# The gate side of a feed-forward on centred rows, multiplied by the inverse deviation behind its product

### What does this kernel compute?

```python
def _layer_norm(x, g, b):
    m = jnp.mean(x, axis=-1, keepdims=True)
    v = jnp.mean(jnp.square(x - m), axis=-1, keepdims=True)
    return (x - m) * jax.lax.rsqrt(v + EPS) * g + b

def _geglu_ff(x, w1, b1, w2, b2):
    h = x @ w1 + b1                       # 160 -> 1280
    a, gate = jnp.split(h, 2, axis=-1)    # 640 value, 640 gate columns
    return a * jax.nn.gelu(gate, approximate=False) @ w2 + b2

x = _geglu_ff(_layer_norm(x, ln3_g, ln3_b), ff_w1, ff_b1, ff_w2, ff_b2) + x
```

### What was edited?

The third layer norm's centred rows are transposed as soon as they are centred. On their way out of PSUM they get the gain, and a 129th column of the same tile holds the offset `b`. The gate tiles are products with these 129 columns: 128 of them still lack the inverse deviation of their token, and the 129th is the offset's product. The inverse deviation is spread over partitions by a transpose of a broadcast column. VectorE multiplies the gate tiles by it and adds the 129th column to the bias `b1`, and Gelu reads the result from SBUF. The value tiles stay on the scaled rows, whose transposes now stand between the two gate tiles' products. The product of the last bias moves from behind the feed-forward's tiles to the wait for the layer norm (and its bank from 4 to 0), the products of zeros there go from ten to four, and the copy of the residual rows goes behind `ntail`.

```diff
+GATE = TOK + 1
-WARM_UP, WARM_KEYS, WARM_TURNS, WARM_AFTER_A2 = 6, 2, 4, 10
+WARM_UP, WARM_KEYS, WARM_TURNS, WARM_AFTER_A2 = 6, 2, 4, 4
...
-        ((3, 6), [("LT", 2), ("LTT", 2)]), ((1, 2, 5, 7), [("F", n) for n in range(4)]), ((4,), [("F2",)]),
+        ((3, 6, 7), [("CT",), ("CTT",), ("R",)]), ((3, 6), [("LT", 2), ("LTT", 2)]), ((1, 2, 5, 7), [("F", n) for n in range(4)]), ((0,), [("F2",)]),
...
 # TensorE
+            def turn_centred():
+                free("CT")
+                free("CTT")
+                pe.wait_ge(centred, 5)
+                nc.tensor.transpose(bank("CTT")[:, 0:TOK], z[:, 2, MAIN:], ident).then_inc(*fills("CTT"))
+                pe.wait_ge(centred, 6)
+                nc.tensor.transpose(bank("CT")[:, 0:TOK], z[:, 2, 0:MAIN], ident).then_inc(*fills("CT"))
+
+            def spread_rstd():
+                free("R")
+                pe.wait_ge(rstd_done, 3)
+                nc.tensor.transpose(bank("R")[:, 0:TOK], rstd[:, 2, :].broadcast_to([128, TOK]), ident).then_inc(*fills("R"))
+
+            def gate_tails():
...
+                for m in range(3):
+                    for n in range(2):
+                        if m < TEN_TILES[n][1]:
+                            nc.tensor.matmul(bank("F", n)[:, m * GATE:m * GATE + GATE], tails_ff[row_group(n), m * 128:m * 128 + 128], ctail[row_group(n), :],
+                                             start=(m == 0), stop=False)
+
+            def gate_mains(n):
+                pe.wait_ge(*is_drained("CT"))
...
+                    done = nc.tensor.matmul(bank("F", n)[:, m * GATE:m * GATE + GATE], w1[:, WFF, col:col + 128], cT[:, :], start=False, stop=(m == count - 1))
+                done.then_inc(*fills("F", n))
+
+            def turn_scaled():
...
+            def value_tails():
+                pe.wait_ge(*is_drained("LTT", 2))
...
             pe.wait_ge(*is_drained("AV", 2, 0))
+            free("F2")
+            products(bank("F2")[:, 0:DIM], [(ones[:, :], bias[:, 3 * DIM:4 * DIM])], True, False)
             warm(WARM_AFTER_A2, place[("AV", 2, 0)][0])
-            turn_normalised(2)
-            ten_tails(WFF, 2, "F", tails_ff)
-            for n in range(len(TEN_TILES)):
+            turn_centred()
+            spread_rstd()
+            gate_tails()
+            gate_mains(0)
+            turn_scaled()
+            gate_mains(1)
+            value_tails()
+            for n in (2, 3):
                 ten_mains(WFF, 2, "F", n, FB)
             pe.wait_ge(ld_w2, 16)
-            free("F2")
-            products(bank("F2")[:, 0:DIM], [(ones[:, :], bias[:, 3 * DIM:4 * DIM])], True, False)
...
 # ScalarE
+            act.wait_ge(*is_filled("CTT"))
+            nc.scalar.activation(ctail[:, 0:TOK], bank("CTT")[:, 0:TOK], ACT.Copy, scale=ln_g[:, 5:6]).then_inc(*drains("CTT"))
+            act.wait_ge(*is_filled("CT"))
+            nc.scalar.activation(cT[:, 0:TOK], bank("CT")[:, 0:TOK], ACT.Copy, scale=ln_g[:, 4:5]).then_inc(*drains("CT"))
+            act.wait_ge(*is_filled("R"))
+            nc.scalar.activation(rstd_row[:, :], bank("R")[:, 0:TOK], ACT.Copy).then_inc(*drains("R"))
             normalised(2)
             for c in range(FB):
                 n, at = ten_place(c)
-                act.wait_ge(*is_filled("F", n))
-                nc.scalar.activation(gate[:, c, :], bank("F", n)[:, at * TOK:at * TOK + TOK], ACT.Gelu, bias=b1[:, FB + c:FB + c + 1]).then_inc(gate_done, 1)
+                if at == 0:
+                    act.wait_ge(gate_scaled, n + 1)
+                    act.wait_ge(gate_biased, n + 1)
+                nc.scalar.activation(gate[:, c, :], gate_in[:, c, :], ACT.Gelu, bias=gate_bias[:, c:c + 1]).then_inc(gate_done, 1)
...
 # VectorE
-                nc.vector.tensor_copy(xb[:, k + 1, :], x).then_inc(*drains("OUT", k))
+                if k < 2:
+                    nc.vector.tensor_copy(xb[:, k + 1, :], x).then_inc(*drains("OUT", k))
+            def gate_inputs(n):
+                first, count = TEN_TILES[n]
+                hidden = bank("F", n)[:, 0:count * GATE].rearrange("p (m t) -> p m t", t=GATE)
+                dve.wait_ge(*is_drained("R"))
+                dve.wait_ge(*is_filled("F", n))
+                nc.vector.tensor_tensor(gate_in[:, first:first + count, :], hidden[:, :, 0:TOK],
+                                        rstd_row[:, :].unsqueeze(1).broadcast_to([128, count, TOK]), ALU.mult).then_inc(gate_scaled, 1)
+                nc.vector.tensor_tensor(gate_bias[:, first:first + count].unsqueeze(2), hidden[:, :, TOK:GATE],
+                                        b1[:, FB + first:FB + first + count].unsqueeze(2), ALU.add).then_inc(gate_biased, 1)
...
             normalise(2)
             normalised_tail(2)
+            nc.vector.tensor_copy(xb[:, 3, :], bank("OUT", 2)[:, 0:DIM]).then_inc(*drains("OUT", 2))
+            gate_inputs(0)
+            gate_inputs(1)
...
 # GpSimd, between the first layer norm and the self-attention
+            pool.wait_ge(ld_vectors, 16)
+            nc.gpsimd.tensor_copy(ctail[:, TOK:GATE], ln_b[:, 5:6]).then_inc(b_columns, 1)
+            nc.gpsimd.tensor_copy(cT[:, TOK:GATE], ln_b[:, 4:5]).then_inc(b_columns, 1)
```

More of the change, by code:

```diff
@@ L150, in two_layers @@
         oT = sb("oT", [128, MB, TOK])
+        cT, ctail = sb("cT", [128, GATE]), sb("ctail", [128, GATE])
+        rstd_row = sb("rstd_row", [128, TOK])
+        gate_bias, gate_in = sb("gate_bias", [128, FB]), sb("gate_in", [128, FB, TOK])
         gate, gated = qT[:, 0:FB, :], qT[:, FB:2 * FB, :]
@@ L173, in two_layers @@
         stats_done, centred, rstd_done, z_done = sem("stats_done"), sem("centred"), sem("rstd_done"), sem("z_done")
+        b_columns, gate_scaled, gate_biased = (sem(n) for n in ("b_columns", "gate_scaled", "gate_biased"))
         gate_done, gated_done, y_done, stored = (sem(n) for n in ("gate_done", "gated_done", "y_done", "stored"))
@@ new lines, in spread_rstd @@
+            def spread_rstd():
[3 more added lines that the diff above has]
+            def gate_tails():
+                pe.wait_ge(b_columns, 2)
+                pe.wait_ge(*is_drained("CTT"))
+                pe.wait_ge(ld_tail[WFF], 16 * TAIL_LOADS[WFF])
+                for n in range(2):
+                    free("F", n)
+                for m in range(3):
+                    for n in range(2):
+                        if m < TEN_TILES[n][1]:
+                            nc.tensor.matmul(bank("F", n)[:, m * GATE:m * GATE + GATE], tails_ff[row_group(n), m * 128:m * 128 + 128], ctail[row_group(n), :],
+                                             start=(m == 0), stop=False)
@@ new lines, in gate_mains @@
+            def gate_mains(n):
+                pe.wait_ge(*is_drained("CT"))
+                pe.wait_ge(ld_w1[WFF], 16)
+                first, count = TEN_TILES[n]
+                for m in range(count):
+                    col = 128 * (first + m + FB)
+                    done = nc.tensor.matmul(bank("F", n)[:, m * GATE:m * GATE + GATE], w1[:, WFF, col:col + 128], cT[:, :], start=False, stop=(m == count - 1))
+                done.then_inc(*fills("F", n))
+            def turn_scaled():
+                free("LT", 2)
+                free("LTT", 2)
+                pe.wait_ge(z_done, 5)
+                nc.tensor.transpose(bank("LTT", 2)[:, 0:TOK], scaled[:, 2, MAIN:], ident).then_inc(*fills("LTT", 2))
+                pe.wait_ge(z_done, 6)
+                nc.tensor.transpose(bank("LT", 2)[:, 0:TOK], scaled[:, 2, 0:MAIN], ident).then_inc(*fills("LT", 2))
@@ new lines, in value_tails @@
+            def value_tails():
+                pe.wait_ge(*is_drained("LTT", 2))
+                for n in (2, 3):
+                    free("F", n)
+                for m in range(3):
+                    for n in (2, 3):
+                        if m < TEN_TILES[n][1]:
+                            nc.tensor.matmul(bank("F", n)[:, m * TOK:m * TOK + TOK], tails_ff[row_group(n), m * 128:m * 128 + 128], ntail[row_group(n), :],
+                                             start=(m == 0), stop=False)
```

### Where does the old version spend its time?

How to read it: one execution, slowest core, us unless ns; L and a number is a source line. 1 busy time by engine, 2 the same in 40 slices (tenths; PEclk the granted TensorE clock), 3 DMA queues, 4 the chain that set the end, 5 groups by cost and what they waited for, 6 DMA issues and landing times.

```text
span 76.0 us, 1731 instructions; the slowest of 8 cores (75.5 to 76.0 us)
## 1 busy us (share of the span) xinstructions
PE 68.5 (90%) x646; PEld 58.5 (77%) x646; DVE 33.1 (44%) x95; ACT 34.4 (45%) x141; POOL 15.4 (20%) x23
## 2 busy tenths in 40 slices
PE   4999969997979999997899997999989998989970
PEld 4989559976969998565899995998346997978950
DVE  2002897803820367989300065249557000380350
ACT  0602399620041339899037004127998637411700
POOL 7990000000200002559400020000553300020000
PEclk9999999999999999999999999999999999999999
DMA  0988999999899998998700000000000000000001
GB/s 0 250 104 239 262 305 279 314 307 327 249 293 333 295 316 258 255 190 328 234 0 9 0 0 0 0 0 9 0 0 0 0 0 9 0 0 0 0 0 43
DMA packets 6713, 9.89 MB, mean 130 GB/s; under 512 B 721, under 2 KB 5041, under 8 KB 6706
## 3 DMA queue, kind: packets, MB, share of 16 engines
q1 hardware_dynamic: 6512, 9.60, 44.9%
q10 hardware_dynamic: 194, 0.20, 0.9%
HBM read 9.71 MB, written 0.08 MB: 129 GB/s over the span
## 4 chain that ended last, share of the span: by engine, by line
PE 72%; ACT 12%; DVE 6%; DMA 4%; issue 2%; POOL 1%; DVEq 0%
PE bank L251 24%; PE bank L381 13%; ACT probs L562 11%; PE bank L298 7%; PE bank L261 6%; PE bank L330 6%; PE bank L286 4%; DMA first_k<-in_first_k 4%; PE bank L309 3%; PE bank L413 2%; DVE nmax L669 2%; PE bank L393 2%; PE bank L541 2%; DVE ntail L756 2%; PE bank L268 1%
## 5 line engine op out<-in xcount | busy, mean ns | idle before, releaser
L562 ACT ACTIVATE probs<-bank,nmax 128x77 f32<-128x77 f32 (+1 forms) x52 | 17.0, 376 | 4.9 <-DVE nmax L669 4.9
L845 POOL TENSOR_TENSOR probs<-probs,recip 128x512 f32<-128x512 f32 (+1 forms) x10 | 8.6, 869 | 22.2 <-DVE recip L688 22.2
L562 ACT ACTIVATION_READ_ACCUMULATOR probs<-bank,nmax 128x1 f32 x52 | 12.5, 243 | 0.0
L381 PE MATMUL bank<-nT,w 128*128 128x128 f32 x80 | 10.0, 280 | 0.0
L381 PEld LDWEIGHTS bank<-nT,w 128*128 128x128 f32 x80 | 9.2, 192 | 0.5
L298 PE MATMUL bank<-second,probs 128*77 128x128 f32 (+1 forms) x60 | 8.7, 276 | 1.0 <-ACT probs L562 0.6
L298 PEld LDWEIGHTS bank<-second,probs 128*77 128x77 f32 (+1 forms) x60 | 6.9, 146 | 3.4 <-issue 3.1
L261 PE MATMUL bank<-zeros 128*128 128x128 f32 x52 | 8.5, 323 | 1.1 <-DVE zeros L655 1.1
L669 DVE TENSOR_REDUCE nmax<-bank 128x4 f32<-128x308 f32 (+3 forms) x17 | 7.7, 495 | 2.7 <-PE bank L286 2.5
L261 PEld LDWEIGHTS bank<-zeros 128*128 128x128 f32 x52 | 7.9, 234 | 1.1 <-DVE zeros L655 1.1
L849 POOL TENSOR_TENSOR rstd<-ve,half 128x1 f32<-128x1 f32 x3 | 1.7, 551 | 29.0 <-DVE ve L742 29.0
(11 more groups left out here) (102 smaller groups left out, 95.0 us busy)
## 6 DMA issues: line engine op xcount, KB each, us to landing
w<-in_w SPq DMA_DIRECT2D x5, 640.0 KB, 8.2
wo<-in_wo SPq DMA_DIRECT2D x2, 800.0 KB, 12.4
wk<-in_wk SPq DMA_DIRECT2D x2, 640.0 KB, 9.3
wv<-in_wv SPq DMA_DIRECT2D x1, 1280.0 KB, 17.2
w<-in_w SPq DMA_DIRECT2D x1, 400.0 KB, 5.9
second<-in_second SPq DMA_DIRECT2D x1, 384.0 KB, 6.5
first_k<-in_first_k SPq DMA_DIRECT2D x2, 128.0 KB, 3.3
tails_qk<-in_tails SPq DMA_DIRECT2D x4, 64.0 KB, 6.1
```

The source lines that it names most:

```text
L381: return nc.tensor.matmul(dst[:, n * TOK:n * TOK + TOK], w1[:, w, col:col + 128], nT[:, :], start=False, stop=last)
L562: done = nc.scalar.activation(probs[:, g, c], bank("S", a, tile)[:, j * keys:j * keys + keys], ACT.Exp, bias=nmax[:, a, g, first + j:first ...
L845: nc.gpsimd.tensor_tensor(p, p, recip[:, a, g, :].unsqueeze(2).broadcast_to([128, 4, keys]), ALU.mult).then_inc(norm_done, 1)
```

### How fast was the old version?

| what | value |
|---|---|
| device time, median of 3 runs | 77.96 us (77.87 to 78.08) |
| the profiled execution's own time | 77.77 us |
| its span, slowest core | 76.0 us (cores 75.5 to 76.0) |
| TensorE busy, whole span | 68.5 us (90%) |
| VectorE, ScalarE, GpSimd busy | 33.1, 34.4, 15.4 us |
| TensorE's granted clock from 65.4 to 74.0 us | 1.00 in every stretch |
| TensorE busy 65.40 to 67.60, 67.60 to 69.40, 69.40 to 71.90 us | 2.20, 1.40, 2.50 us |
| L748, L750: scaled rows, tail then main | begin at 67.09 and 67.29 us, 0.29 and 0.28 us |
| L756: `ntail` out of PSUM (VectorE) | begins at 68.03 us, 0.41 us |
| L599: `nT` out of PSUM (ScalarE) | begins at 68.14 us, 0.46 us |
| L751: copy of the residual rows (VectorE) | begins at 67.49 us, 0.32 us |
| L541: products with `w2` (TensorE) | begin at 71.98 us, 1.59 us |

### What was predicted before the run?

The prediction took a chain through TensorE to set the end: gate tails 0.85 us earlier, partly paid back by transposes and a longer gate path, moved the multiplication from 71.54 to about 71.0, giving 77.5 us, range 77.15 to 78.0.

### Faster or slower?

The kernel now needs 0.72% more time.

The changed kernel takes 78.51 us, the kernel before 77.94 us in the same session: 1.0072 times as long, 95% interval 1.0055 to 1.0088, or 0.43 to 0.69 us slower. The forecast was 77.5 us, some 0.45 us faster.

A forecast was written before the change was run, and what follows sets the result against it.

The forecast's parts named there:

- the first transpose could start on the centred rows: TensorE, third layer norm: with four products of zeros left, the first transpose loads at about 66.75 us instead of 67.61.
- head start: Gate's tail products on TensorE: they start near 67.65 us instead of 68.50, 0.85 us earlier, partly paid back later.
- Two more transposes on TensorE: TensorE before the value tiles: they cost about 0.25 us, so the third tile is filled near 70.95, not 71.5 us.
- the granted clock would hold: TensorE's clock: no drop expected, as the gaps left on TensorE are short.
- the moved bias product would bring little: Last bias product, moved ahead to the layer norm's wait: it was overlapped before, so moving it brings little; no size given.
- The way to slower that I named: VectorE's queue: late value tail and dearer gate scaling start Gelu only near 71.2 us; 78.25 us; slower had chance 0.14.
- VectorE's copy of the value side's tail: VectorE before scaling the gate tiles: value tail (0.41 us) and residual copy (0.32) run from about 69.2 to 69.8 us.
- The forecast gain of 0.5 us: Start of the value tiles' multiplication, and with it the end: moves from 71.54 to about 71.0 us.

### Why was the prediction wrong?

The main cause: running the gate ahead splits the feed-forward's ten 32-row tail products into two blocks of five, and a block of five takes TensorE as long as the block of ten did. The one block took 0.87 us before; the two take 0.86 us each. Split that way in the kernel before, with nothing else of the change, the feed-forward ended 1.04 us later and the kernel took 78.97 us against 77.95. With the second block left out of the changed kernel (its value tiles then lack 32 of their 160 channels), it took 77.83 us, and the stretch from the layer norm's statistics to the last addition shrank from 8.37 to 7.73 us.

Why a block costs the same: each tile's tail weights lie in their own 32 rows of the array, and the order went round the tiles. Four tiles on four row groups advanced together, in six steps: up to three products in line in a group, of two instructions each. Two tiles on two groups need the same six steps. By the single starts in the trace of the kernel before, the first step took 0.21 us, the next four 0.45 us together, and the following main product's weights came 0.21 us after the last start, in all 0.87 us; a second block pays all of that again. The same ten products ordered tile by tile, so that neighbours share a group, took 1.31 us. The Trainium skill, page "TensorE: Matmul & The Clock Gate", section "Part 3: Packing small matmuls — row/col tiling", says that small products whose operands lie in different row groups run concurrently; the durations of this case agree (ten products in 0.87 us, five in 0.86).

Point by point:

- That the first transpose could start on the centred rows, behind fewer products of zeros, was right: 1.11 us after the statistics began (forecast 1.06, before 1.92), and the gate's tails began at 1.92 instead of 2.81. The head start of 0.89 us (forecast 0.85) was real.
- The step that failed is what the head start was set against: "Two more transposes on TensorE cost about 0.25 us before the value tiles, so the third tile is filled near 70.95, not 71.5." The transposes did cost 0.22 us (69.49 to 69.71), but the sum had no term for a second block: it took the ten tail products to cost in two blocks what they had cost in one, 0.94 us on the chain, without a reason. The second block stood for 0.86 us, and with the pause of 0.14 us ahead of it (70.24 to 70.38) for 1.00. In the kernel before with its block split the pause was 0.12 us, though the rows were long there, so that little of the 0.14 can be a wait for rows. So 0.89 us won against 1.00 and 0.22 paid, with 0.06 us elsewhere, leaves the multiplication 0.39 us later: it starts 6.24 us after the statistics instead of 5.85, where the forecast had 5.3.
- That the granted clock would hold was right: it is 1.00 (2.4 GHz) on every core, with four products of zeros in place of ten.
- That the moved bias product would bring little was right in kind. From the first multiplication to the weights of the first product with w2 it is now 0.46 us, before 0.40; with the 0.39 us this makes up the 0.45 us to the last addition. The products at the end have the same spacing, and no run isolates what the 0.06 us are.
- The way to slower that I named was VectorE's queue ahead of Gelu: Gelu late, at 5.5 us after the statistics, and a time of 78.25 us. That this lies near the measured 78.51 us is luck, as another mechanism set it. VectorE's copy of the value side's tail did come late, 3.86 us after the statistics, where I had put about 3.5, behind gate tails that took 0.86 us and not the half of 0.94. But Gelu started at 5.13 us, and its first output then waited 0.7 us for the value tile. With the residual copy moved out of VectorE's way Gelu started 0.23 us earlier, and the multiplication did not.
- The forecast gain of 0.5 us was too large even without the second block. In the kernel that left it out the multiplication started 5.60 us after the statistics, 0.25 us under the kernel before. The third value tile and Gelu's first output then came within some 0.03 us of one another, so that both paths would have to be shortened for more.

Neither the second pair of transposes nor the moved bias product nor the 129th column is the main loss: all three were still there in the run that left out only the value tails and regained 0.64 us of the stretch, and the kernel before with its block split, which has none of them, lost a microsecond.

### What carries over to other kernels?

In this kernel a block of products with few rows, in an order that goes round the row groups, is priced by the longest line in one group and by its start and end, not by the number of products. Splitting such a block in two, so that one half may start early, pays for the block twice. The order matters too: with the same lines in the groups, but one group after the other, the block took 1.31 us instead of 0.87. Before moving half of a block ahead, look at how its instructions overlap, and set the head start against a whole further block, here 0.89 us won against 1.00 us. Where a wait has two releasers, move one of them by an experiment, or compare the time from each releaser with runs in which it certainly was the last, before believing the name that the profile gives.

### What did the runs show of the hardware?

- Ten 32-row fp32 products on four row groups took 0.87 us, five on two groups 0.86 us, and ten ordered so that neighbours share a group 1.31 us. In that last order two further groups began once three of the first group's six instructions had started, as the single starts of its trace read.
- Going from 128-row products to a block of 32-row ones showed a pause of 0.12 us in the weight loads, though the block's operands had long been ready. The whole price of a second block in the kernel before was 1.04 us, 0.18 more than the block itself. The Trainium skill, page "TensorEngine Tiling (Array Packing)", section "Key Properties", says that changing the tiling mode drains TensorE; the pause agrees with that, though no run here parts the drain from other costs of the switch.
